# GpSimd left with weight splits and tiny steps; recurrent products in fp32; a new order

## The edit

Normalisations 1 and 2 are applied on ScalarE as 0 and 3 were (so GpSimd also makes their bias, `nb`). The loop term, two steps on GpSimd (`e2`, `s`), becomes one fused step `e` on VectorE, four instructions per chain. The low part of h1 moves from GpSimd to VectorE. The recurrent products h @ Whh.T are one fp32 product per gate where there were three fp32r ones, so the high and low parts of `h` within a window and of Whh (`H`, `L`, `U*H`, `U*L`) go. Tiles `xn`, `hsH`, `hsL`, `WhhH`, `WhhL` go, `tc` gets tiles of its own where it lay in WihT. All starts in PLAN are new (not shown here).

```diff
-                pe += [at + "rH", at + "rig", at + "rfo"]
+                pe += [at + "rig", at + "rfo"]
...
-        if not (last and p == MAX_SKIP):
+        if last and p < MAX_SKIP:
             dve += [at + "H", at + "L"]
...
-        "pool": ["rs0", "nb0", "e2", "s", "rs1", "nb1", "h1L", "rs2", "nb2"],
+        "pool": ["rs0", "nb0", "rs1", "nb1", "rs2", "nb2"],
...
-        tc, c2 = [WihT[:, c, :] for c in range(CHAINS)], flat_of(e2)
+        tc, c2 = per_chain("tc", [COLS]), flat_of(e2)
...
-                if step == "e2":
-                    pool.wait_ge(*after("front", "dve", c, "g"))
-                    g.tensor_tensor(e2[c][:, :, :], h[c][:, :, :], gg[c][:, :, 2:3].to_broadcast([P, GB, P]), ALU.mult
-                                    ).then_inc(done, 1)
...
-                if step == "s":
...
-                    g.tensor_tensor(u1[c][:, :, :], u1[c][:, :, :], e2[c][:, :, :], ALU.add).then_inc(done, 1)
...
+                if step == "h1L":
+                    dve.wait_ge(*after("front", "act", c, "h1H"))
+                    v.tensor_tensor(flat(hL[c]), flat(h[c]), flat(hH[c]), ALU.subtract).then_inc(done, 1)
...
+                if step == "e":
...
+                    for b in range(GB):
+                        ins = v.scalar_tensor_tensor(out=u1[c][:, b, :], in0=h[c][:, b, :], scalar=gg[c][:, b, 2:3],
+                                                     in1=u1[c][:, b, :], op0=ALU.mult, op1=ALU.add)
...
             def normed_relu(dst, src, stage, c, tag, done, graphs=range(GB)):
-                if tag in ON_ACT:
...
-                else:
-                    act.wait_ge(*after(stage, "dve", c, "xn" + tag))
-                    a(dst[c][:, graphs[0]:graphs[-1] + 1, :], xn[c][:, graphs[0]:graphs[-1] + 1, :], ACT.Relu
-                      ).then_inc(done, 1)
+                act.wait_ge(*after(stage, "pool", c, "nb" + tag))
+                for b in graphs:
+                    ins = a(dst[c][:, b, :], src[c][:, b, :], ACT.Relu, bias=nb[c][:, b:b + 1], scale=rs[c][:, b:b + 1])
+                ins.then_inc(done, 1)
...
+            def recurrent_products(places, weights, x_):
+                for which, dst in places:
+                    ins = mm_(dst, weights[:, which * P:(which + 1) * P], x_, start=False, stop=True,
                               skip_group_check=True)
                 return ins
...
-                if what == "rH":
-                    pe.wait_ge(*after_const("pool", f"U{p}L"))
-                    pe.wait_ge(*after("pair", "dve", k, f"{p}.{s - 1}H"))
-                    high_products(places, WhhH[:, p - 2, :], WhhL[:, p - 2, :], hsH2[k][:, 0:n], ()).then_inc(done, 1)
-                else:
-                    pe.wait_ge(*after("pair", "dve", k, f"{p}.{s - 1}L"))
-                    low_products(places, WhhH[:, p - 2, :], hsL2[k][:, 0:n], True).then_inc(done, 1)
+                pe.wait_ge(*after("pair", "dve", k, f"{p}.{s - 1}h"))
+                places = [(which, gate_bank[k][which][:, at_0:at_0 + n]) for which in {"rig": (I, G), "rfo": (F, O)}[what]]
+                recurrent_products(places, WhhT[:, p - 2, :], hs2[k][:, 0:n]).then_inc(done, 1)
```

More of the change, by code:

```diff
@@ L71 @@
     "const": {
[L72 to L77, removed]
+        "pe": ["warm1", "colsum", "warm0"],
+        "act": ["t0", "t1", "semH", "Wg0H", "t2", "W1H", "W2H"],
+        "dve": ["warm", "half", "in0", "out0", "colsum", "out1", "in1", "ebH", "a_in", "identr", "a_out", "identb",
+                "ebL", "gb", "w2", "gbO", "w2r", "w1", "gbIF", "W4H", "W3H", "maskb", "w2b", "w1r"],
+        "pool": ["zero", "ones", "ident", "r0", "dg", "onesb", "sem1", "sem0", "r1", "semL", "W2L", "Wg0L", "W1L",
+                 "W3L", "W4L"],
     },
@@ L95 @@
 }
[L97 to L101, removed]
 STAGES = tuple(STEPS)
@@ L110 @@
         "const": {
-            "warm1": (1305,), "warm0": (4114,), "colsum": (6400,),
+            "warm1": (1305,), "colsum": (6400,), "warm0": (6622,),
         },
         "front": {
[4 rows of a table removed]
-            "sem": (32107, 38174, 44293, 51979),
[4 rows of a table added]
+            "sem": (34693, 31813, 41772, 47513),
         },
         "gcn": {
-            "q": (43405, 51091, 59868, 60756), "w0": (47701, 55747, 61644, 63474), "w1": (49675, 58279, 73229, 68975),
-            "w2": (54859, 62586, 79054, 71279),
+            "q": (45708, 40884, 53132, 61110), "w0": (51282, 46596, 57200, 67778), "w1": (54020, 50394, 59521, 71161),
+            "w2": (56312, 52244, 63060, 75023),
         },
         "lstm": {
[5 rows of a table removed]
[5 rows of a table added]
         },
         "pair": {
[8 rows of a table removed]
[7 rows of a table added]
         },
         "att": {
[5 rows of a table removed]
[5 rows of a table added]
         },
@@ L150 @@
         "const": {
-            "semH": (8940,), "t0": (9364,), "t1": (12203,), "t2": (14964,), "Wg0H": (16948,), "W1H": (19960,),
-            "W2H": (23153,), "U2H": (23685,),
+            "t0": (11840,), "t1": (16610,), "semH": (17033,), "Wg0H": (17954,), "t2": (25293,), "W1H": (31622,),
+            "W2H": (32154,),
         },
         "front": {
[6 rows of a table removed]
[6 rows of a table added]
         },
         "gcn": {
-            "qH": (45440, 52181, 60958, 61988), "y0": (48821, 56867, 62788, 64594),
-            "hin": (55949, 63676, 80520, 72370),
+            "qH": (46798, 41974, 54222, 64033), "y0": (52662, 47715, 58488, 69121),
+            "hin": (57402, 53334, 67499, 76113),
         },
         "lstm": {
[7 rows of a table removed]
[7 rows of a table added]
         },
         "pair": {
[9 rows of a table removed]
[9 rows of a table added]
         },
         "att": {
[5 rows of a table removed]
[5 rows of a table added]
         },
@@ L195 @@
         "const": {
-            "warm": (750,), "half": (1152,), "identb": (1796,), "identr": (1932,), "in0": (6400,), "out0": (6536,),
-            "in1": (6673,), "out1": (6877,), "a_out": (7858,), "a_in": (8326,), "colsum": (8832,), "ebH": (9036,),
-            "maskb": (9239,), "ebL": (9376,), "W3H": (19996,), "gb": (23984,), "U4H": (24071,), "gbO": (29845,),
-            "w2": (29920,), "w2r": (32459,), "w2b": (32918,), "gbIF": (40098,), "U3H": (40176,), "w1": (40513,),
-            "W4H": (40717,), "w1r": (41053,),
+            "warm": (750,), "half": (5729,), "in0": (6400,), "out0": (7796,), "colsum": (7932,), "out1": (8666,),
+            "in1": (8870,), "ebH": (9075,), "a_in": (9278,), "identr": (9482,), "a_out": (9619,), "identb": (9823,),
+            "ebL": (9960,), "gb": (23565,), "w2": (29767,), "gbO": (29971,), "w2r": (32993,), "w1": (37024,),
+            "gbIF": (37492,), "W4H": (39578,), "W3H": (48568,), "maskb": (71520,), "w2b": (73826,), "w1r": (88419,),
         },
         "front": {
[7 rows of a table removed]
[7 rows of a table added]
         },
         "gcn": {
-            "qL": (46073, 52814, 61592, 62807), "y1": (50765, 60238, 74466, 70334),
-            "hinL": (56583, 64476, 81191, 73300),
+            "qL": (47431, 42607, 54856, 64666), "y1": (55463, 51484, 62063, 73219),
+            "hinL": (58035, 53968, 68793, 77539),
         },
         "lstm": {
[7 rows of a table removed]
[6 rows of a table added]
         },
         "pair": {
[9 rows of a table removed]
[7 rows of a table added]
         },
         "att": {
[6 rows of a table removed]
[6 rows of a table added]
         },
@@ L245 @@
         "const": {
-            "ones": (750,), "onesb": (912,), "zero": (1074,), "ident": (1312,), "sem0": (7379,), "sem1": (7627,),
-            "dg": (7875,), "semL": (10217,), "r0": (11171,), "r1": (12817,), "Wg0L": (25741,), "W2L": (26349,),
-            "U2L": (35282,), "U4L": (36697,), "W4L": (42133,), "U3L": (43356,), "W3L": (44771,), "W1L": (48259,),
+            "zero": (750,), "ones": (912,), "ident": (7379,), "r0": (12453,), "dg": (14941,), "onesb": (15416,),
+            "sem1": (15578,), "sem0": (15826,), "r1": (22212,), "semL": (25627,), "W2L": (32876,), "Wg0L": (36000,),
+            "W1L": (42722,), "W3L": (49709,), "W4L": (51100,),
         },
         "front": {
[3 rows of a table removed]
+            "rs0": (6167, 8839, 13729, 18473), "nb0": (7211, 9883, 14773, 19517), "rs1": (21000, 24415, 31404, 34788),
+            "nb1": (22044, 25459, 32448, 35832), "rs2": (41510, 37931, 48741, 53687),
+            "nb2": (42554, 38975, 50932, 54731),
         },
         "att": {
-            "wh1": (132770, 132833, 140190, 141465), "rs3": (140253, 138909, 146549, 145337),
-            "nb3": (141297, 139953, 147593, 146381),
+            "wh1": (126310, 133770, 133833, 133707), "rs3": (132481, 136135, 138282, 140429),
+            "nb3": (133525, 137179, 139326, 141473),
         },
@@ L312, in graph_layers_kernel @@
         WihH, WihL = sb("WihH", [MAX_SKIP, 4 * P], F32R), sb("WihL", [MAX_SKIP, 4 * P], F32R)
-        WhhH, WhhL = sb("WhhH", [MAX_SKIP - 1, 4 * P], F32R), sb("WhhL", [MAX_SKIP - 1, 4 * P], F32R)
```

(143 more changed lines are left out.)

## The computation

```python
h = relu(layernorm(x)); x = x + gated_in_out_loop(h, adj)      # layer 0: two adjacency products, sigmoid gates, loop term
h = relu(layernorm(x)); x = x + three_part_gcn(h, adj)         # layer 1: diagonal, upper, lower part, own weights each
h = relu(layernorm(x)); x = x + gcn_gcn_lstm(h, adj)           # layer 2, below
h = relu(layernorm(x)); x = x + graph_attention(h, adj)        # layer 3

def gcn_gcn_lstm(h, adj):
    h = relu(adj @ (h @ Wg0 + bg0)); h = relu(adj @ (h @ Wg1 + bg1))
    for p in range(1, 5):                       # windows of p nodes
        wins = windows(h, p)                    # (graphs * (128 // p), p, 128)
        last = lstm_last(Wih[p-1], Whh[p-1], bias[p-1], wins)   # p steps, zero start
        h[:, p-1::p] = last                     # written back to each window's last node
    return h
def step(h, c, x_t):                            # gates i, f, g, o
    g = x_t @ Wih.T + h @ Whh.T + bias
    c = sigmoid(f) * c + sigmoid(i) * tanh(g); h = sigmoid(o) * tanh(c)
```

## Baseline

| what | value |
|---|---|
| median of 3 runs | 180.52 us |
| the profiled execution, its own time | 178.81 us |
| its span on the slowest core | 177.1 us |
| TensorE matmul busy | 151.6 us, 86% |
| VectorE busy | 138.5 us, 78% |
| ScalarE busy | 108.2 us, 61% |
| GpSimd busy | 47.6 us, 27% |
| granted TensorE clock, slowest core | 0.951 |

### One profiled run, no edit

How to read it: one execution, slowest core, us unless ns; L and a number is a source line. 1 busy time by engine, 2 the same in 40 slices (tenths; PEclk the granted TensorE clock), 3 DMA queues, 4 the chain that set the end, 5 groups by cost and what they waited for, 6 DMA issues and landing times.

```text
span 177.1 us, 2759 instructions; the slowest of 8 cores (175.3 to 177.1 us)
## 1 busy us (share of the span) xinstructions
PE 151.6 (86%) x889; PEld 123.2 (70%) x889; DVE 138.5 (78%) x426; ACT 108.2 (61%) x263; POOL 47.6 (27%) x62
## 2 busy tenths in 40 slices
PE   6959968785999999999999997889777956399992
PEld 2346735473988988899979996759656845385681
DVE  3764699999898757669898978896886779477794
ACT  2196793636074638669787874654817380879990
POOL 2478786974967201000000000000000000513000
PEclk9996999999699999999999999999999995589999
DMA  4799300000000000000000000000000000000035
GB/s 94 173 192 272 120 0 0 6 0 0 2 6 0 0 0 0 4 0 0 4 0 0 0 0 4 2 2 0 0 4 0 0 0 0 0 0 0 4 88 151
DMA packets 7226, 4.98 MB, mean 28 GB/s; under 512 B 811, under 2 KB 6316, under 8 KB 7212
## 3 DMA queue, kind: packets, MB, share of 16 engines
q1 hardware_dynamic: 7212, 4.81, 10.6%
HBM read 3.76 MB, written 1.05 MB: 27 GB/s over the span
## 4 chain that ended last, share of the span: by engine, by line
PE 49%; DVE 28%; ACT 13%; issue 3%; POOL 3%; DMA 2%; SPq 0%; DVEq 0%; POOLq 0%
PE bank L1043 8%; ACT z L884 7%; PE bank L1051 7%; PE bank L1045 7%; PE bank L1010 6%; PE bank L998 3%; PE bank L948 3%; DVE st L641 3%; DVE hL L741 3%; DVE xn L657 3%; PE bank L986 2%; DVE xin L799 2%; DMA xin<-in_x 2%; PE bank L1018 2%; DVE u L751 2%
## 5 line engine op out<-in xcount | busy, mean ns | idle before, releaser
L884 ACT ACTIVATE z<-bank,gb 128x256 f32<-128x256 f32 (+2 forms) x78 | 37.3, 527 | 26.8 <-PE bank L1051 26.4
L532 POOL TENSOR_TENSOR rs<-ve,half 128x4 f32<-128x4 f32 x16 | 17.6, 1104 | 26.6 <-DVE ve L652 26.6
L559 POOL MEMSET wh<- 128x4 f32 x4 | 0.4, 105 | 77.4 <-DVE e L728 77.4
L1043 PE MATMUL bank<-hH,WihH 128*128 128x256 f32 (+1 forms) x56 | 18.9, 349 | 1.8 <-ACT z L884 1.6
L1043 PE MATMUL bank<-hsH,WhhH 128*128 128x256 f32 (+1 forms) x56 | 15.9, 308 | 3.8 <-DVE hsH L733 3.8
L657 DVE TENSOR_SCALAR xn<-x,mv,rs 128x128 f32<-128x128 f32 x32 | 17.8, 616 | 1.6 <-POOL rs L532 1.6
L1045 PE MATMUL bank<-hH,WihL 128*128 128x256 f32 (+1 forms) x56 | 18.1, 333 | 0.0
L1051 PE MATMUL bank<-hL,WihH 128*128 128x256 f32 (+1 forms) x56 | 15.7, 339 | 2.0 <-DVE hL L741 1.9
L1045 PE MATMUL bank<-hsH,WhhL 128*128 128x256 f32 (+1 forms) x56 | 15.4, 299 | 0.0
L1043 PEld LDWEIGHTS bank<-hsH,WhhH 128*128 128x128 f32 x56 | 11.0, 197 | 4.7 <-issue 4.7
L868 ACT ACTIVATE z<-bank 128x384 f32<-128x384 f32 x16 | 7.7, 490 | 10.1 <-PE bank L998 10.0
(11 more groups left out here) (150 smaller groups left out, 401.8 us busy)
## 6 DMA issues: line engine op xcount, KB each, us to landing
xin<-in_x SPq DMA_DIRECT2D x8, 128.0 KB, 5.1
WihT<-in_wih_t SPq DMA_DIRECT2D x1, 1024.0 KB, 10.9
out<-xin SPq DMA_DIRECT2D x8, 128.0 KB, 1.9
WhhT<-in_whh_t SPq DMA_DIRECT2D x1, 768.0 KB, 9.4
mats<-in_sem_gcn_w SPq DMA_DIRECT2D x1, 320.0 KB, 8.3
graph_t<-in_graph SPq DMA_DIRECT2D x1, 256.0 KB, 4.8
rows_bc<-in_rows SPq DMA_DIRECT2D x1, 192.0 KB, 6.1
attW<-in_att_w SPq DMA_DIRECT2D x1, 64.0 KB, 7.4
```

Of the source, the lines that this page charges most:

```text
L532: g.tensor_tensor(rs[c][:, :], ve[c][:, 0, :], half[:, :], ALU.pow).then_inc(done, 1)
L884: return a(dst, src, ACT.Tanh, bias=gb[:, p - 1, which:which + 1], scale=(1.0 if which == G else 0.5) * (1.0 if p == 1 else 0.5))
L1043: mm_(dst, high[:, which * P:(which + 1) * P], xH, start=which in opens, stop=False, skip_group_check=True)
```

## Expected

Bounds: VectorE from 30 to 45 us, TensorE from about 60 to 105 us, then latency of two LSTM chains. Sum: 180.5 - 4 (front) - 4 (recurrence) + 1.5 (slower products) = 174.0 us, range 169.5 to 178.5 us.

## On the chip

The edit saved 7.7% of the run time.

The changed kernel takes 0.923 of the time before, with a 95% interval of 0.920 to 0.926: about 166.4 us (executions of 166.38 and 166.48 us), 13.9 us less than the 180.42 us that the kernel before had in these comparisons. The predicted 174.0 us, with its range of 169.5 to 178.5 us, was too slow: the direction was right, the size not.

A forecast was written before the change was run, and what follows sets the result against it.

The forecast's parts named there:

- TensorE's dense stretch starts perhaps 4 us earlier: Front stage: less VectorE work lets TensorE's full stretch begin about 4 us sooner, counted as 4 us off the total.
- about 10 us of VectorE's work go: Front stage, VectorE: normalisations free 17.8 us; loop term returns about 4.4, low part of h1 about 2.8.
- ScalarE has room: Front stage: ScalarE takes four scaled activations for one and has room; no time was charged for it.
- gains nothing in the new order: Front, strongest way to the other side: no gain, all 4 us of added TensorE time count, 184.5 us; slower had chance 0.09.
- 4 us saved, 1.5 us paid: Recurrent steps: 1.1 us saved per step, 4 us counted; slower fp32 products cost 1.5 us where TensorE is full.
- the feared 1.5 us on a full TensorE: Recurrent products: fp32 adds about 4 us of TensorE time over 14 steps, perhaps 1.5 us where TensorE is full.

## Looking back

### Why the prediction had the direction right and the size wrong

**The main cause.** The 13.9 us come from the moved work and the new order together, and from neither alone. All the new work in the old order takes 180.11 us (1.001 of before); the new order with the front's old work, the recurrence in fp32, takes 182.35 us (1.008); all of it together takes 0.923. In the new order each part is worth much: putting the loop term and the low part back on GpSimd costs 7.4 us, the normalisations back on VectorE 7.0 us, the split recurrence 10.4 us, each good to about 2 us. The sum, 24.8 us, is more than the whole gain: the new order is fitted to the new work and gives up half to three quarters of its gain when one part is put back.

**Front: "TensorE's dense stretch starts perhaps 4 us earlier", since about 10 us of VectorE's work go.** This is the step that failed. Take the four weight products of layer 1 (bursts, one per chain of graphs) as marks. The first starts only 1.2 us earlier than before (33.9 against 35.1 us, medians of the cores), the last 8.7 us earlier (50.9 against 59.6): the stretch didn't start 4 us earlier, it became denser. From the first burst to the last it takes 17.0 us where it took 24.7. That is the work of the new list. In the old one TensorE took the chains one by one, each with a copy by ScalarE in its middle; in the new one two chains alternate, so one's copies pass behind the other's products, and the first two bursts come 3.2 us apart. With all the new work in the old list the stretch still took 24.0 us; with the front's old work in the new list 20.1 us, but then it started at 42.2 us, because the path to the end ran through VectorE's normalisations until about 50 us. In the kernel before the path ran through VectorE's normalisations until 37 to 52 us, and with all the new work in the old list through TensorE's products and the copies between them. So the front had two limits of about the same length, VectorE's work and the serial list, and taking away one left the other: the three moves alone in the old list made the kernel 1.5 us slower, the normalisations alone 0.4% faster.

"ScalarE has room" was read from its busy share, and that was not where it had room: in the old list the moved normalisation, 1.5 to 1.6 us of ScalarE in place of one ReLU of 0.63 us, made TensorE wait twice for 0.7 us where it had not waited. The longest wait, for a copy, was there before already (1.89 us, behind a ReLU that waited for VectorE) and only fell to 1.48 us.

A rival is the clock: in the kernel before, one burst took 4.4 to 4.6 us in place of 2.94 us on five of eight cores (granted clock 0.80 from 44 to 52 us on the slowest), in the changed kernel on none. That is the smaller part of the gain, since on the three cores without a slow burst the stretch took 22.9 to 24.3 us. What the clock gives back behind layer 1 was not separated.

**The new order had no term of its own.** The sum priced each piece of work in the place it had before, and the order stood only as a risk ("gains nothing in the new order"). In the sum's own terms, the front was put at 4 us and measured 8.7 us to the last burst of layer 1; the recurrence was put at 2.5 us net, and from that burst to the end the kernel took 4.3 us less (112.2 against 116.5 us); together that is the 13.0 us by which the span fell.

**Recurrence: 4 us saved, 1.5 us paid.** The durations were right: four fp32 products of 336 columns take 2.26 us (2.25 predicted), the first two gates 1.13 us as predicted, though ten of the fourteen steps have only 256 columns (1.73 us). The net 2.5 us were low: alone in the old order the fp32 recurrence gave 4.0 us (176.59 us, 0.978), and the feared 1.5 us on a full TensorE didn't show in the total. In the new order it is worth 10.4 us: from the start of layer 1's last burst to the end, the kernel took 112.2 us with fp32 products and 122.2 us with split ones. There the path to the end stands in VectorE's queue, casts and subtractions among it; how much of the 10 us each of them holds was not measured.

**What stays open.** Which single steps of the new list matter was not tried, nor why the split recurrence costs 10.4 us in it where it cost 4.0 us in the old one.

**GpSimd beside VectorE.** The 17.8 us that the moved normalisations took on VectorE were to a good part not their own work. VectorE's instructions in the kernel before, slowest core:

```profile
37.99 4.03 DVE L657 TENSOR_SCALAR xn<-x,mv,rs 128x128 f32<-128x128 f32 x4
...
46.82 1.11 DVE L657 TENSOR_SCALAR xn<-x,mv,rs 128x128 f32<-128x128 f32 x4 [0.17 <-POOL rs L532]
```

GpSimd's instructions at that time, same core:

```profile
37.93 1.27 POOL L542 TENSOR_TENSOR hL<-h,hH 128x512 fp32r<-128x512 f32 x1
39.16 2.52 POOL L525 TENSOR_TENSOR WhhL<-WhhT,WhhH 128x512 fp32r<-128x512 f32 x2
```

The same four instructions take 1.11 us alone and 4.03 us beside GpSimd's large ones; eight groups at 1.11 us would be 8.9 us, and they took 17.8. The Trainium skill, page "SBUF — State Buffer", section "Who interferes with whom", has VectorE in its two-port modes and GpSimd share a port pair as an exclusive lock: whoever issues first holds it for the whole instruction, and the other blocks. The trace agrees with such a block (4.03 against 1.11 us), though no run shows which mode these instructions are in. It isn't the main cause: with the loop term and the low part moved alone in the old order, the group fell from 17.8 to 13.1 us and the kernel by 0.8%. Nor does it explain by itself why these two steps cost 7.4 us on GpSimd in the new order, for there VectorE had no normalisations; the path to the end ran through GpSimd's own steps, 1.24 to 1.30 us each.

### What to carry to other kernels

Where every engine works through a fixed list, a change of work is to be priced together with the list: ask which instruction will stand in front of the one that another engine waits for, and not how much room the engine's busy share leaves. A move that gives nothing in the old order isn't refuted, and an order that loses with the old work isn't either; try both together, and after that put single parts back to see which of them the order needs. Here the relief of the busy engine counted only once the dense engine's waits were filled by another chain's work: two limits of the same length hide each other.

### What the runs showed of the hardware that was not expected

- The cores of one execution lay 6 us apart with the same program: the new work in the old order ended after 174.0 us on core 0 (clock 0.980) and after 180.2 us on core 5 (0.948). After the same wait of 1.48 us, the second weight burst took 2.94 us on core 0 and 4.57 us on core 5; but 3.3 of the 6 us were there at the first burst, where the granted clock of the first 20 us had been 1.00 on core 0 and 0.83 on core 5. The time of a kernel is that of its slowest core, so a wait on TensorE cost more than its length on the core where the clock fell behind it. In the changed kernel on core 3 the granted clock stayed at 1.00, the upper of TensorE's two levels (2.4 and 1.2 GHz), from the first to the 135th microsecond. The Trainium skill, page "TensorE: Matmul & The Clock Gate", section "Part 1: The HAM clock gate", lets the clock depend on how busy the engine has been recently; in these runs one core's clock fell at that wait and another's didn't.
- Four fp32 products of 336 columns took 2.26 us (1.73 us for 256 columns). Split into twelve fp32r products they took about 1.9 us in the kernel before, and a cast and a subtraction on VectorE came first, 0.33 and 0.50 us at 336 columns: about 2.7 us by the sum. In a chain of dependent steps the slower products were the shorter way.
